# A GRU recurrence on eight cores: r's transposition goes to SBUF, and the turned rows of r and z lie innermost

### Which function is being tuned?

```python
def _L0_cond_ref(x, mask, Wq, Wo):            # attention over x, q = k = v
    ...
def cell(h, x):
    gi = x @ W_ih + b_ih                      # (16, 1536)
    gh = h @ W_hh + b_hh
    i_r, i_z, i_n = jnp.split(gi, 3, axis=-1)
    h_r, h_z, h_n = jnp.split(gh, 3, axis=-1)
    r = jax.nn.sigmoid(i_r + h_r)
    z = jax.nn.sigmoid(i_z + h_z)
    n = jnp.tanh(i_n + r * h_n)
    h_new = (1.0 - z) * n + z * h
    return (h_new, h_new)
...
x = x + _L0_cond_ref(x, cond_2048, L0_cond_Wq, L0_cond_Wo)      # x: (16, 256, 512)
x = x + _L1_cond_ref(cond_2048, x, ...)       # 256 steps of cell, h: (16, 512)
```

### Which lines change?

The turned r of both parts was one tile in PSUM with the layout (32 columns, 2 chunks) per partition, the chunk innermost. It becomes one SBUF tile for each part, as the turned z already was. In both tiles the layout becomes (2 chunks, 32 columns): a transposition of 32 x 32 now writes 32 neighbours per partition, where it wrote every second element. The two sigmoids read the same four values per partition through a rearranged view. The transposition of n, which goes straight into `n_pairs`, stays as it was.

```diff
-    turned_z = [sb(f"turned_z_{p}", [P, DK, PC]) for p in range(PARTS)]
+    turned_r, turned_z = ([sb(f"turned_{g}_{p}", [P, PC, DK]) for p in range(PARTS)] for g in ("r", "z"))
...
-    all_turned_r = ps("turned_r", (P, PARTS, DK, PC))
-    turned_r = [all_turned_r[:, p, :, :] for p in range(PARTS)]
...
-                act.activation(r_pairs[p][:, :, :, 1], turned_r[p][:, 0:B, :], ACT.Sigmoid).then_inc(pairs_made[p], 1)
+                act.activation(r_pairs[p][:, :, :, 1], turned_r[p][:, :, 0:B].rearrange("p c b -> p b c"), ACT.Sigmoid).then_inc(pairs_made[p], 1)
...
-                act.activation(z_triples[p][:, :, :, 2], turned_z[p][:, 0:B, :], ACT.Sigmoid)
+                act.activation(z_triples[p][:, :, :, 2], turned_z[p][:, :, 0:B].rearrange("p c b -> p b c"), ACT.Sigmoid)
...
-            turn(turned_r[p][:, :, :].rearrange("p o c -> p c o"), t, p, 0).then_inc(r_turned[p], 1)
+            turn(turned_r[p][:, :, :], t, p, 0).then_inc(r_turned[p], 1)
             turn(n_pairs[p][:, t:t + DK // B, :, :, 0].rearrange("p s b c -> p c (s b)"), t, p, 2).then_inc(pairs_made[p], 1)
-            turn(turned_z[p][:, :, :].rearrange("p o c -> p c o"), t, p, 1).then_inc(z_turned[p], 1)
+            turn(turned_z[p][:, :, :], t, p, 1).then_inc(z_turned[p], 1)
```

### Where does the old version spend its time?

The page is one execution under the profiler, slowest core; times in us unless marked ns, Lnnn a source line. Parts: engine busy times, 40 slices in busy tenths (PEclk is TensorE's granted clock), DMA queues, the critical chain, the costliest instruction groups (busy, mean ns, idle before and its releaser), DMA issues.

```text
span 942.7 us, 42710 instructions; the slowest of 8 cores (937.9 to 942.7 us)
## 1 busy us (share of the span) xinstructions
PE 881.0 (93%) x18598; PEld 488.1 (52%) x18598; DVE 494.7 (52%) x2669; ACT 445.0 (47%) x1945; POOL 194.1 (21%) x611
## 2 busy tenths in 40 slices
PE   6698989999999999999999999999999999999997
PEld 2222365555555555555555555555555555555443
DVE  3657455555555545555555555555555555555554
ACT  1244534444444545444545445444444444444443
POOL 3576831111111111111111111111111211111111
PEclk8799999999999999999999999999999999999999
DMA  7784200000000000000000000000000000000000
GB/s 126 125 189 148 102 8 3 8 3 9 3 10 3 9 3 19 3 9 4 9 3 6 5 3 20 4 9 3 9 3 9 3 4 20 3 9 3 9 2 13
DMA packets 15919, 22.01 MB, mean 23 GB/s; under 512 B 1866, under 2 KB 12786, under 8 KB 15732
## 3 DMA queue, kind: packets, MB, share of 16 engines
q1 hardware_dynamic: 15732, 19.29, 9.0%
HBM read 9.78 MB, written 1.05 MB: 11 GB/s over the span
## 4 chain that ended last, share of the span: by engine, by line
PE 60%; DVE 15%; ACT 8%; issue 2%; DVEq 0%
PE sums L913 57%; DVE turned_r L852 6%; ACT z_triples L820 4%; DVE states L865 4%; ACT h_triples L823 4%; DVE n_pairs L852 4%; PE gi_sum L894 3%; DVE turned_z L852 2%; PE y_turned L906 0%; PE gi_sum L889 0%; ACT L808 0%; ACT y_rows L802 0%; ACT n_pairs L786 0%; ACT sums L797 0%; DVE y L715 0%
## 5 line engine op out<-in xcount | busy, mean ns | idle before, releaser
L913 PE MATMUL sums<-whh,states 128*2 128x192 f32 x16384 | 725.3, 326 | 32.8 <-DVE states L865 28.6
L913 PEld LDWEIGHTS sums<-whh,states 128*2 128x2 f32 x16384 | 381.1, 85 | 322.8 <-DVE states L865 140.1
L818 ACT ACTIVATE r_pairs<-turned_r 128x4 f32<-128x4 f32 x512 | 89.7, 175 | 371.2 <-DVE turned_r L852 371.2
L852 DVE STREAM_TRANSPOSE turned_r<-sums 128x64 f32<-128x64 f32 x512 | 130.8, 255 | 245.6 <-PE sums L913 245.6
L763 POOL COPY h_triples<-states 128x4 f32<-128x4 f32 x512 | 102.0, 199 | 684.6 <-DVE states L865 684.6
L865 DVE TENSOR_TENSOR_SCAN states<-z_triples,h_triples 128x12 f32<-128x12 f32 x512 | 93.5, 183 | 141.1 <-ACT h_triples L823 141.1
L852 DVE STREAM_TRANSPOSE n_pairs<-sums 128x64 f32<-128x64 f32 x512 | 133.8, 261 | 0.0
L820 ACT ACTIVATE z_triples<-turned_z 128x4 f32<-128x4 f32 x512 | 106.2, 207 | 37.3
L823 ACT ACTIVATE h_triples<-n_pre 128x8 f32<-128x8 f32 x512 | 107.2, 209 | 0.0
L852 DVE STREAM_TRANSPOSE turned_z<-sums 128x64 f32<-128x64 f32 x512 | 106.0, 207 | 0.0
L861 DVE TENSOR_TENSOR_SCAN n_pre<-r_pairs,n_pairs 128x8 f32<-128x8 f32 x512 | 89.5, 175 | 0.0
(11 more groups left out here) (81 smaller groups left out, 259.8 us busy)
## 6 DMA issues: line engine op xcount, KB each, us to landing
wih<-in_wih SPq DMA_DIRECT2D x4, 768.0 KB
whh<-in_whh SPq DMA_DIRECT2D x4, 768.0 KB
keys<-q_hi SPq DMA_DIRECT2D x12, 128.0 KB, 3.9
qrys<-q_hi SPq DMA_DIRECT2D x12, 128.0 KB, 3.9
x_proj<-in_x SPq DMA_DIRECT2D x4, 256.0 KB, 3.0
keys<-q_mid SPq DMA_DIRECT2D x8, 128.0 KB, 4.5
qrys<-q_mid SPq DMA_DIRECT2D x8, 128.0 KB, 4.8
x_res<-in_x SPq DMA_DIRECT2D x2, 512.0 KB, 6.6
```

The costliest lines, as they stand in the source:

```text
L818: act.activation(r_pairs[p][:, :, :, 1], turned_r[p][:, 0:B, :], ACT.Sigmoid).then_inc(pairs_made[p], 1)
L852: return dve.transpose(out, sums[t % 2][:, p, gate * PC * DK:gate * PC * DK + PC * DK])
L913: mm = pe.matmul(sums[t % 2][DK * j:DK * j + B, p, 0:SUMS], states[:, t, k // PC, :, k % PC, 2], whh[:, k, j, p, :], start=False, stop=(k ...
```

### How fast was the old version?

| | |
|---|---|
| time, median of 3 runs | 944.27 us (942.83 to 944.46) |
| profiled execution, its own time | 944.44 us |
| span of the profile (slowest core, core 1) | 942.7 us; the cores 937.9 to 942.7 |
| granted TensorE clock, share of full speed | 0.984 on this core, 0.984 to 0.990 over all |
| busy: TensorE matmuls / VectorE / ScalarE / GpSimd | 881.0 / 494.7 / 445.0 / 194.1 us |
| chain that ended last: matmuls into `sums` | 57% of the span |
| chain: transpositions into `turned_r` / `n_pairs` / `turned_z` | 6% / 4% / 2% |
| chain: `z_triples` / `h_triples` (ScalarE), `states` (VectorE) | 4% / 4% / 4% |

### Faster or slower?

The kernel now needs 0.92% more time.

The kernel became slower: 952.18 us against 944.37 us, with a ratio of 1.0092 and a 95% interval of 1.0078 to 1.0106. The profiled execution has a span of 950.0 us against 942.7 us, both on core 1, at the same granted clock of 0.984. The number of instructions is the same, 42710.

What follows compares the result with a forecast made beforehand. The prediction took the loop of both parts' chains and the matmuls as the bound. r's path gains 16 to 45 ns a part, taken as 33; 512 times that is 17 us off, giving 927 us, range 914 to 939.

Steps and rivals of the forecast that it cites:

- the chains of both parts lie in one loop with the matmuls: In the recurrence, both parts' chains and the matmuls behind the second state form one loop; a nanosecond saved counts 512 times.
- the sigmoid gives back 32 ns for reading SBUF: In each part, r's sigmoid takes 207 ns from SBUF, as z's does, against 175 from PSUM: 32 ns lost.
- the transposition saves 48 ns: In each part, r's transposition takes 255 ns into PSUM, z's 207 into SBUF; writing r to SBUF saves about 48 ns.
- neighbours may save some 30 ns more: In the transpositions, writing neighbouring elements may bring 30 ns more, lifting r's path gain from 16 to some 45 ns.
- z's path gains what VectorE gives up, about 50 ns: In each part, z's path to the tanh gains the time VectorE gives up, about 50 ns.
- the two paths have both just arrived when the tanh starts at 504.32: At the tanh, z's sigmoid and the first scan (ending 504.28) have both just arrived; the later path's gain counts.
- The prediction's way to a slower kernel, at 960 us: r's transposition saves nothing, only its sigmoid's 32 ns remain: 512 times that, 16 us more, 960 us; slower had chance 0.08.

### Why was the prediction wrong?

Each of the 256 steps goes through two parts of 256 features. In a part two paths lead to the tanh: r's path (VectorE turns r, ScalarE takes its sigmoid, VectorE makes the tanh's argument with the first scan) and z's path (VectorE turns z, ScalarE takes its sigmoid just ahead of the tanh).

The main cause: r's sigmoid lies on the path of every part, and reading r from SBUF takes it 208 ns where reading PSUM took 175. With that read alone moved to SBUF (the sigmoid then reads zeros in place of r) the kernel took 960.35 us against 944.72, a ratio of 1.0171 (1.0153 to 1.0190). VectorE's transposition into SBUF gives back only 15 ns of the 33; with the transposition alone moved the kernel took 939.29 us, a ratio of 0.9937 (0.9914 to 0.9960). The two together make +1.08%; moving r with both of its ends, the chunk still innermost, measured +1.09% (0.90 to 1.28), and the whole change +0.92% (0.78 to 1.06).

Step by step, the prediction held:

- that the chains of both parts lie in one loop with the matmuls, and that a nanosecond of a part counts 512 times. This was right. The change made a part 18 to 19 ns longer; 512 x 18 ns is 9.2 us, and the recurrence, from the first of r's transpositions to the last, became 9.3 us longer at the median of the cores. With the read alone moved it became 16 us longer, where 512 x 33 ns is 17.
- that the sigmoid gives back 32 ns for reading SBUF. This was right: 33 ns. The Trainium skill, "VectorE: DVE Perf Modes", in the section on the TRN2 errata, has a table in which ScalarE's fixed cost is 224 cycles with a source in SBUF and 172 with one in PSUM. At the page's 1.2 GHz the difference would be some 43 ns, an estimate; the trace agrees in the direction and has 33 ns, which decides.
- that the transposition saves 48 ns, because r's took 255 ns into PSUM and z's 207 into SBUF. **This is the step that failed.** It saved 15 ns. The two rows differed in more than the destination: r's is the first of the three transpositions of a part, z's the third, and they read other columns of the sums. After the change both write the same layout into SBUF, and r's still takes 240 ns and z's 207. So 33 of the 48 ns never belonged to the write to PSUM. Which of the remaining differences makes these 33 ns no run separates; a start behind a wait accounts for some 20 ns in one part of the two (0.27 us behind a wait in part 0, 0.25 without one in part 1).
- that neighbours may save some 30 ns more. The prediction said that no row gave this a price, and yet 17 of the 33 ns that it forecast for a part came from there (48 - 32 = 16 without them). This term was wrong too: with the layout alone changed the two transpositions took 256 and 207 ns, against 255 and 207, and the kernel took 946.03 us, a ratio of 1.0011 (1.0000 to 1.0023). With 15 in place of 48 alone the prediction's sum comes to nothing, 15 - 32 + 17 = 0; without the neighbours as well, and with the measured 33 for the sigmoid, r's path is 18 ns longer, which is the measured loss.
- that z's path gains what VectorE gives up, about 50 ns. This was wrong: it gained nothing. The three transpositions start 0.16 to 0.18 and 0.13 us apart wherever r is written, so that a shorter r did not make z earlier; in part 0 z's was ready 0.515 us behind the start of r's before and after.
- that the two paths have both just arrived when the tanh starts at 504.32. This was not so. The tanh did not wait for the end of z's sigmoid (504.15 + 0.21 = 504.36); it started 0.036 to 0.038 us behind the end of the first scan, on the average of the steps, in the kernel before, after the change and with either end moved alone. r's path was the later one, by at least the 13 ns by which the tanh came earlier when the transposition alone was moved. That is why the transposition alone was worth 0.63%, and why a longer r's path was paid for at once. The chain of waits on the page hides it: before and after, it comes to the tanh through z's sigmoid and names neither r's sigmoid nor the first scan.

The prediction's way to a slower kernel, at 960 us, was that the 255 ns come from the start behind a wait and from reading PSUM, so that only the sigmoid's 32 ns remain. It had the sign and the main term right. Its reasons for the 255 ns were not shown: the start behind a wait accounts for a part only, and z's transposition reads PSUM too and takes 207 ns. It was too high by the 15 ns that the transposition does give back; without them the kernel did take 960.35 us.

### What carries over to other kernels?

Moving a tile has two prices, one for the engine that writes it and one for the engine that reads it. Take each from a row in the same place of its engine's order: here two transpositions with the same kind of source, destination and layout differed by 33 ns, more than twice what the destination was worth. Where the start of the next instruction did not depend on the end of the one before, a shorter instruction moved only those that wait for its own result. And where two paths arrive close together, the chain of waits may name the wrong one; lengthening one of them alone showed which came last.

### What did the hardware show?

- The same transposition takes longer in part 0, where VectorE begins it after a wait of 0.95 to 0.96 us, than in part 1, where it follows another instruction: into PSUM 0.27 and 0.25 us, into SBUF 0.25 and 0.23 in the timelines. That gap of 0.02 us is as large as the one between the destinations.
- Of three transpositions in a row with 64 columns, the last one shows 207 to 209 ns in the runs here, whether it writes every second element or 32 neighbours; the first shows 240 to 241 ns into SBUF and 255 to 256 into PSUM.
- A sigmoid of four elements per partition shows 207 to 210 ns from SBUF and 175 to 177 from PSUM, in every kernel here.
